# Moving the parts of keys and queries to their rows inside SBUF instead of through DRAM

### What does this kernel compute?

```python
def attn(x):                                   # x is layer-normed
    q, k, v = split(x @ w_attn + b_attn)       # 32 heads of 16
    scores = einsum('bqhd,bkhd->bhqk', q, k) / 16 + slopes * (key_pos - query_pos)
    p = softmax(where(causal, scores, -inf))
    return einsum('bhqk,bkhd->bqhd', p, v) @ w_proj + b_proj

def ffn(x):                                    # x is layer-normed
    return (silu(x @ w_gate.T) * (x @ w_up.T)) @ w_down.T

x = x + attn(layernorm(x))
x = x + ffn(layernorm(x))
```

### Which lines change?

Each part is sent straight from `k_part` or `q_part` to the partitions of every term that uses it, by one transfer of SBUF to SBUF for each term: six for the keys of a group and six for its queries, all issued by SyncE. ScalarE issues none of them now. Weight chunks 4 to 7 are issued after the transfers of groups 0 to 3, chunk 8 after chunk 7. ScalarE makes the parts of group 3 right after those of group 2, VectorE makes the rests of group 2 before the maxima and those of group 3 after the first two heads, and GpSimd does both groups' third parts before the low part of chunk 6.

```diff
@@ -42,7 +42,6 @@
 Q_TERM = (0, 1, 2, 0, 1, 0)
 K_TERM = (0, 0, 0, 1, 1, 2)
 TERMS = len(Q_TERM)
-K_ROWS = ((0, 3), (3, 2), (5, 1))
 ROW_X = TERMS * HD
 EXTRA = 5
 K_MAX = ROW_X + 1
@@ -99,8 +98,6 @@
 
 
 def kernel_body(nc, x_d, xo_d, w_d, bqk_d, bv_d, bp_d, mqk_d, mkq_d, ident_d, sel_d, qrows_d, krows_d, out_d):
-    stack_q = nc.dram_tensor("stack_q", [G, TERMS, P, OWN], BF16, kind="Internal").ap()
-    stack_k = nc.dram_tensor("stack_k", [G, TERMS, P, S], BF16, kind="Internal").ap()
     with ExitStack() as ctx:
         def sb(name, shape, dt=F32):
             return ctx.enter_context(nc.sbuf_tensor(name, shape, dt))
@@ -188,9 +185,8 @@
         part2_done = sem("part2_done")
         part3_dve = sem("part3_dve")
         part3_pool = sem("part3_pool")
-        q_stored = sem("q_stored")
-        k_stored = [sem(f"k_stored{i}") for i in range(3)]
-        stacked = [sem(f"stacked{g}") for g in range(G)]
+        k_moved = sem("k_moved")
+        q_moved = sem("q_moved")
         v_done = sem("v_done")
         v_copied = sem("v_copied")
         s_done = sem("s_done")
@@ -243,11 +239,12 @@
             part, rest = ((k_part, k_rest), (q_part, q_rest))[c]
             eng.tensor_tensor(part[:, 2, :], rest[:, :], part[:, 1, :], ALU.subtract).then_inc(done, 1)
 
-        def store_keys(eng, g, i):
-
-            r, m = K_ROWS[i]
-            eng.dma_start(stack_k[g, r:r + m].rearrange("r p s -> p r s"),
-                          k_part[:, i:i + 1, :].broadcast_to([P, m, S])).then_inc(k_stored[i], 16)
+        def move_part(eng, g, c, i):
+
+            part, stack, terms, done = ((k_part, k_st, K_TERM, k_moved), (q_part, q_st, Q_TERM, q_moved))[c]
+            for r in range(TERMS):
+                if terms[r] == i:
+                    eng.dma_start(stack[r * HD:(r + 1) * HD, g * HG:(g + 1) * HG, :], part[:, i, :]).then_inc(done, 16)
 
         def qk_bank(g, c):
 
@@ -314,24 +311,13 @@
 
             def stack(g):
 
-                heads = slice(g * HG, (g + 1) * HG)
-
-                def load_keys(i):
-                    r, m = K_ROWS[i]
-                    sp.wait_ge(k_stored[i], (g + 1) * 16)
-                    sp.dma_start(k_st[r * HD:(r + m) * HD, heads, :],
-                                 stack_k[g, r:r + m].rearrange("r (e h) s -> (r e) h s", h=HG)).then_inc(stacked[g], 16)
-
-                third_parts_made(sp, g, 0)
-                store_keys(sp, g, 2)
-                third_parts_made(sp, g, 1)
-                for r, m in K_ROWS:
-                    sp.dma_start(stack_q[g, r:r + m].rearrange("r p s -> p r s"), q_part[:, 0:m, :]).then_inc(q_stored, 16)
-                for i in range(len(K_ROWS)):
-                    load_keys(i)
-                sp.wait_ge(q_stored, (g + 1) * 48)
-                sp.dma_start(q_st[0:ROW_X, heads, :],
-                             stack_q[g].rearrange("r (e h) s -> (r e) h s", h=HG)).then_inc(stacked[g], 16)
+                for c in range(2):
+                    sp.wait_ge(part1_done, 2 * g + c + 1)
+                    move_part(sp, g, c, 0)
+                    sp.wait_ge(part2_done, 2 * g + c + 1)
+                    move_part(sp, g, c, 1)
+                    third_parts_made(sp, g, c)
+                    move_part(sp, g, c, 2)
 
             for t in range(TT):
                 sp.dma_start(x_tok[:, t, :], x_d[t]).then_inc(x_in[t], 16)
@@ -342,16 +328,16 @@
             load_chunk(1)
             load_chunk(2)
             load_chunk(3)
+            stack(0)
+            load_chunk(4)
             sp.dma_start(mask_qk[:, :], mqk_d).then_inc(mask_in, 16)
-            load_chunk(4)
+            stack(1)
             load_chunk(5)
-            stack(0)
+            stack(2)
             load_chunk(6)
-            stack(1)
+            stack(3)
             load_chunk(7)
-            stack(2)
             load_chunk(8)
-            stack(3)
             load_chunk(9)
             sp.dma_start(x1[:, :, :], xo_d.rearrange("t p d -> p t d")).then_inc(xo_in, 16)
             sp.dma_start(b_proj[:, :], bp_d.rearrange("(a d) -> a d", a=1).broadcast_to([P, D])).then_inc(xo_in, 16)
@@ -396,8 +382,8 @@
 
             low(3)
             third_parts(2)
+            third_parts(3)
             low(6)
-            third_parts(3)
             low(7)
             pool.wait_ge(xo_in, 32)
             for t in range(QT):
@@ -419,21 +405,11 @@
 
                 for c, (part, rest) in enumerate(((k_part, k_rest), (q_part, q_rest))):
                     act.wait_ge(qk_done, 2 * g + c + 1)
-                    if g and c == 0:
-                        for s in k_stored:
-                            act.wait_ge(s, g * 16)
-                    if g and c == 1:
-                        act.wait_ge(q_stored, g * 48)
+                    need(act, (k_moved, q_moved)[c], g * TERMS * 16)
                     act.activation(part[:, 0, :], qk_bank(g, c)[:, 0:part.shape[2]], ACT.Identity,
                                    bias=b_qk[:, (1 - c) * G + g:(1 - c) * G + g + 1]).then_inc(part1_done, 1)
-                    if c == 0:
-                        act.wait_ge(part1_done, 2 * g + 1)
-                        store_keys(act, g, 0)
                     act.wait_ge(rest_done, 2 * g + c + 1)
                     act.copy(part[:, 1, :], rest[:, :]).then_inc(part2_done, 1)
-                    if c == 0:
-                        act.wait_ge(part2_done, 2 * g + 1)
-                        store_keys(act, g, 1)
 
             def copy_values(t):
                 act.wait_ge(v_done, t + 1)
@@ -482,6 +458,7 @@
             parts(1)
             high(5)
             parts(2)
+            parts(3)
             act.wait_ge(small_in, 48)
             act.copy(sel[:, :, :, :], sel_raw[:, :, :, :]).then_inc(sel_cast, 1)
             act.wait_ge(zeroed, 4)
@@ -490,7 +467,6 @@
             copy_values(1)
             act.wait_ge(rows_in, 32)
             place_maxima(0)
-            parts(3)
             copy_values(2)
             high(7)
             copy_values(3)
@@ -631,14 +607,13 @@
             rests(0)
             low(4)
             rests(1)
+            rests(2)
             low(5)
             dve.wait_ge(mask_in, 16)
             for h in range(4 * AHEAD):
                 maxima(h)
-                if h in (2, 4):
-                    rests(2, (h // 2 - 1,))
-                if h in (8, 10):
-                    rests(3, (h // 2 - 4,))
+                if h in (0, 1):
+                    rests(3, (h,))
                 if h % 4 == 3:
                     maxima_parts(h // 4)
                 if h in (6, 10):
@@ -761,7 +736,8 @@
                 if t == 1 and h == 0:
                     pe.wait_ge(rows_in, 32)
                 if t == 1 and h % HG == 0:
-                    pe.wait_ge(stacked[h // HG], 64)
+                    pe.wait_ge(k_moved, (h // HG + 1) * TERMS * 16)
+                    pe.wait_ge(q_moved, (h // HG + 1) * TERMS * 16)
 
                 if t == 1:
                     before = h - 1 if h > ONE_BANK else h - 2
```

### What does the profiler show before the change?

The page is one execution under the profiler, slowest core; times in us unless marked ns, Lnnn a source line. Parts: engine busy times, 40 slices in busy tenths (PEclk is TensorE's granted clock), DMA queues, the critical chain, the costliest instruction groups (busy, mean ns, idle before and its releaser), DMA issues.

```text
span 182.8 us, 3064 instructions; the slowest of 8 cores (168.2 to 182.8 us)
## 1 busy us (share of the span) xinstructions
PE 162.9 (89%) x1170; PEld 123.4 (68%) x1170; DVE 109.7 (60%) x254; ACT 75.0 (41%) x120; POOL 48.6 (27%) x44
## 2 busy tenths in 40 slices
PE   7589980899999879939999999999999999999993
PEld 2168870676556436525666676856999999999981
DVE  3578550569999946897758986575743262441113
ACT  2076511503626653652537426216843544511110
POOL 1490040002335200397002273012722135500000
PEclk9957997598888866865788888888888888888888
DMA  7799975899999989907200306000174333000003
GB/s 149 245 317 169 216 198 152 189 354 182 305 242 217 330 203 275 310 18 232 105 1 4 116 23 210 0 0 4 34 255 170 118 116 116 0 4 0 0 0 115
DMA packets 14493, 26.01 MB, mean 142 GB/s; under 512 B 2475, under 2 KB 9419, under 8 KB 14091
## 3 DMA queue, kind: packets, MB, share of 16 engines
q1 hardware_dynamic: 10608, 22.62, 44.4%
q10 hardware_dynamic: 2944, 2.66, 4.9%
q0 software_dynamic: 928, 0.56, 2.5%
HBM read 20.85 MB, written 5.24 MB: 143 GB/s over the span
## 4 chain that ended last, share of the span: by engine, by line
PE 63%; DMA 17%; DVE 10%; ACT 4%; issue 2%; POOL 0%; SPq 0%; ACTq 0%; DVEq 0%
PE bank L696 23%; PE st_ps L696 11%; DMA stack_k<-k_part 11%; PE bank L817 7%; PE st_ps L801 5%; PE bank L774 5%; DMA q_st<-mt 3%; DMA pt<-x 3%; PE bank L713 3%; DVE bank L582 3%; PE st_ps L803 2%; DVE mparts L589 2%; DVE k_rest L567 2%; PE st_ps L898 2%; DVE mparts L591 1%
## 5 line engine op out<-in xcount | busy, mean ns | idle before, releaser
L299 POOL TENSOR_TENSOR w_lo<-w_raw,w_hi 128x1024 fp32r<-128x1024 f32 x14 | 33.9, 2432 | 51.0 <-ACT w_hi L416 32.6
L582 DVE CUSTOM_DVE_ANT_0 bank<-bank,mask_qk_sb 128x512 f32<-128x512 f32 x64 | 34.4, 577 | 9.0 <-PE bank L774 8.8
L455 ACT ACTIVATE pt<-st_ps 128x640 f32<-128x640 f32 x32 | 22.4, 704 | 27.9 <-PE st_ps L803 27.8
L416 ACT CAST w_hi<-w_raw 128x1024 fp32r<-128x1024 f32 x22 | 23.0, 1047 | 0.5
L801 PE MATMUL st_ps<-q_st,k_st 101*128 101x256 bf16 (+3 forms) x128 | 20.0, 260 | 2.0 <-DMA q_st<-mt 2.0
L774 PE MATMUL bank<-k_st,q_st 97*128 97x512 bf16 x64 | 19.8, 383 | 1.6 <-DVE mx L582 1.0
L696 PE MATMUL st_ps<-xT,w_hi 128*128 128x256 f32 x96 | 20.3, 306 | 0.0
L299 DVE TENSOR_TENSOR w_lo<-w_raw,w_hi 128x1024 fp32r<-128x1024 f32 x11 | 15.7, 1433 | 5.5 <-ACT w_hi L416 5.4
L801 PEld LDWEIGHTS st_ps<-q_st,k_st 101*128 101x128 bf16 x128 | 13.9, 111 | 7.3 <-issue 2.5
L696 PEld LDWEIGHTS st_ps<-xT,w_hi 128*128 128x128 f32 x96 | 17.4, 220 | 0.3 <-issue 0.2
L803 PE MATMUL st_ps<-mask_kq_sb,ident_b 128*128 128x64 bf16 x128 | 16.9, 210 | 0.0
(11 more groups left out here) (109 smaller groups left out, 272.0 us busy)
## 6 DMA issues: line engine op xcount, KB each, us to landing
w_raw<-weights SPq DMA_DIRECT2D x25, 512.0 KB, 4.6
stack_k<-k_part ACTq DMA_DIRECT2D x4, 384.0 KB, 8.5
k_st<-stack_k SPq DMA_DIRECT2D x4, 384.0 KB, 5.5
q_st<-stack_q SPq DMA_DIRECT2D x4, 384.0 KB, 6.6
pt<-x SPq DMA_DIRECT2D x4, 256.0 KB, 4.2
stack_k<-k_part ACTq DMA_DIRECT2D x4, 256.0 KB, 9.2
k_st<-stack_k SPq DMA_DIRECT2D x4, 256.0 KB, 4.8
stack_q<-q_part SPq DMA_DIRECT2D x4, 192.0 KB, 5.1
```

The lines of the kernel that those rows point to most:

```text
L299: eng.tensor_tensor(w_lo[:, n % SLOTS, :], w_raw[:, n % RAW, :], w_hi[:, n % SLOTS, :].bitcast(F32), ALU.subtract).then_inc(done, 1)
L416: act.copy(w_hi[:, n % SLOTS, :], w_raw[:, n % RAW, :]).then_inc(w_hi_done, 1)
L455: act.activation(pt_h[h % PT_RING], st_ps[h % 2][:, 0:ST_W], ACT.Exp, scale=1.0 / HD).then_inc(exp_done, 1)
L582: dve.tensor_tensor_reduce(out, out, mask_qk[:, S - n:S], 1.0, NEG, ALU.add, ALU.max, mx[:, h % 4, t:t + 1]).then_inc(maxed, 1)
```

### How fast was the old version?

| what | before |
|---|---|
| median of 3 runs | 177.46 us (176.98 to 182.59) |
| profiled execution's own time | 182.59 us |
| its span on the slowest core, core 0 | 182.8 us |
| spans of the eight cores | 168.2 to 182.8 us |
| PE busy | 162.9 us, 89% |
| DVE busy | 109.7 us, 60% |
| ACT busy | 75.0 us, 41% |
| POOL busy | 48.6 us, 27% |
| DMA | 26.01 MB, of it HBM read 20.85 MB, written 5.24 MB |
| chain that ended last | PE 63%, DMA 17%, DVE 10%, ACT 4% |

### What was expected?

The prediction took a chain through single key and query part buffers to bound the kernel before the first shifted scores: maxima ending near 64 us instead of 58, some 2 of these 6 us back, so +4 us, 181.5 us, range 175 to 189.

### What happened to the run time?

Change in run time: +7.9%.

| what | before | after |
|---|---|---|
| median | 177.46 us | 190.02 us (189.34 to 191.59) |
| ratio to before | | 1.079, 95% interval 1.071 to 1.087 |
| profiled execution's own time | 182.59 us | 190.07 us |
| spans of the eight cores | 168.2 to 182.8 us | 185.0 to 188.3 us |
| core 3, span | 169.3 us | 188.3 us |

The change made the kernel slower by 7.9%. In some runs a few cores are granted a lower clock, as in the profile of before (in the mean 0.80 on core 0, 0.95 on core 3), and the ratios are of undisturbed runs alone, so they are not the quotients of the medians. Core 3 is therefore compared for where the time went. It ends 19.0 us later, and its first shifted score is already 20.4 us later, so all of it is lost ahead of that point. Core 3 is the latest of the eight after: their first shifted scores start at 57.0 to 61.8 us before and at 74.3 to 77.8 us after.

What follows compares the result with a forecast made beforehand.

Steps and rivals of the forecast that it cites:

- the direction: Whole kernel: slower was given 0.50, within 2% 0.33, faster 0.17; +4 us, to 181.5 us.
- the chain's three links: Before the first shifted scores: 12 issues ahead of chunk 4, its cast before parts of group 1, rests 3 before maxima.
- about 12.5 us a turn: Key part to next group's: 6.5 us to last issue, 4.6 chunk landing, 1.05 cast; nothing won; parts 2 near 43 us.
- Landings of 3 to 5 us: Group 3 waits for group 2's moves, which land in 3 to 5 us: keys near 50 us, queries 53 us.
- my sum: Before the first shifted scores: turns, landings and ten heads of maxima with their parts end near 64 us, before at 58.
- Ten heads at 1 us each: After group 3's parts: ten heads of maxima at about 1 us, two 577 ns operations a head with its gaps.
- Some 2 us come back: At the moved maxima: of the 6 us lost some 2 return, as they no longer meet a full DMA queue.
- The rival on the risk side: Stacking transfers: moves into 16 partitions each may run slower than the stores did; no size or chance of its own.

### Why the prediction had the direction and missed the size

**Main cause.** The kernel got slower because of where weight loads and work were put, not because of the transfers. Chunks 4 and 5 are issued behind the twelve transfers of groups 0 and 1, ScalarE casts each before it makes the next group's parts, and those parts start the next twelve transfers. The value products wait for the end of that chain through the low part of chunk 5, and the maxima through VectorE's rests of groups 2 and 3, which now stand ahead of nearly all of them. With loads and order put back and the transfers kept the kernel took 1.003 times the time before (0.993 to 1.012); with the loads alone put back it took 1.036 times, so the first step back and the second are each about half of the loss; with the order alone put back it took 1.123 times, so that order is worth having only where the loads are early; with the transfers taken back and loads and order kept it took 1.107 times. Turning a single link around, the cast of chunks 4 and 5 behind the parts, brought 1.079 down to 1.028 (1.013 to 1.044).

**Direction and the chain's three links: right.** I said that twelve issues would stand ahead of each chunk, that ScalarE would cast it before the next parts, and that group 3's rests would hold the maxima back. All three stand in the chain after. I did not have the value products' wait for the low part of chunk 5, for which TensorE idled 8.9 us until 53.28 us.

**The step that failed: "about 12.5 us a turn".** A turn runs from one group's key part to the next group's. The sum was 6.5 us to the last of twelve issues, 4.6 us to land the chunk behind them, 1.05 us to cast it; that is 12.2 us, said as about 12.5. On core 3 the turns took 17.1 us (17.38 to 34.44) and 14.3 us (to 48.71). The last issue ended 10.2 and 8.2 us after the key part, not 6.5: I had priced an issue at 0.5 us by three query stores of group 1 that took 1.54 us, but the three of group 0 had taken 2.33 us, 0.78 us each. The new ones took 0.58 us in the median, 9.4 us for the twelve of group 0 and 7.5 us for those of group 1. The 4.6 us for the chunk were a median over all 25; behind transfers it was 5.86 and 5.01 us. So parts of group 2 came at 48.7 us where I had 43.

**Landings of 3 to 5 us, also too short.** The parts of group 3 wait for the transfers of group 2. The nearest row, a load into the key stack, had 5.5 us, and the key transfer waited for took 5.63 us. The key parts of group 3 came at 58.3 us where I had 50, the query parts at 61.2 us where I had 53. Turns and landings together are 8 to 9 us of the 14 that I was short at the first shifted score of core 3 (77.8 us, where my sum had 64).

**Copy time, put at nothing.** Under the terms of a turn lies one that the sum did not have, the DMA engines' time for the transfers themselves. The twelve of a group write 1.18 MB; at the 133 GB/s at which such transfers ran alone with full engines that is an estimate of 8.9 us. With the query transfers issued by ScalarE the chunk went out 5.9 us earlier and landed only 1.2 us earlier, and no run came below the 190.02 us of the full change. So the turn is not made of issues alone. "DMA: Bandwidth & Descriptors" of the Trainium skill, section "Issuing engines are not separate DMA queues", says that a second issuing engine saves only the time to issue; the run agrees.

**Ten heads at 1 us each: too small.** From the last rest of group 3 (61.7 us) to the twelfth maximum (76.2 us) it took 14.6 us, 3.6 more than my sum. TensorE sets the pace there, not VectorE. Four value products stand beside the scores of each head. They took 1.71 us for each of the first two heads, which came 2.5 and 2.4 us apart; later they took 0.93 us, and most heads came 1.3 us apart. The windows of core 3 from 59 to 67 us, after and before, show the clock; columns are the stretch, its length, busy us of TensorE, its weight loads, VectorE, ScalarE and GpSimd, PEclk, DMA share and GB/s:

```profile
59.00:67.00 8.00, 6.17 (x17) 4.09 (x18) 6.37 (x21) 3.54 (x6) 3.79 (x3) 0.57 1.10 169
```

```profile
59.00:67.00 8.00, 7.09 (x80) 4.53 (x81) 7.65 (x30) 5.50 (x8) 1.19 (x1) 1.00 1.02 230
```

After, TensorE had just idled 8.9 and 3.7 us, and its granted clock was 0.57, near its lower level of 1.2 GHz; before, it was 1.00. I had no term for that.

**"Some 2 us come back": they did not.** I expected moved maxima to land sooner with 4.6 MB less to move. The one in the chain took 6.80 us at 77.57 us (core 3), where one had taken 6.21 us at 58.94 us (core 0). The key and query transfers were over by then: the last was issued by 66.94 us, and their kind landed within 5.3 us in the median. What the move met was loads. Chunks 7 to 9 were issued together at 66.98 us, behind the last transfers, and five chunks and 768 KB of `x` and bias were issued or landing between 66 and 86 us. That points to the place of the loads again; no run changed it alone. Over the whole span, too, bytes were the wrong measure: packets of the two hardware queues of SyncE and ScalarE took 49.3% of the DMA engines' time before (44.4% and 4.9%) and 49.3% after (49.2% and 0.1%), though 4.7 MB were gone.

**The rival on the risk side: half true.** I named moves into 16 partitions that run slower than the stores. By rate they do: while they ran alone the engines were full at 133 GB/s, against 237 GB/s in a stretch before in which stores, loads back and a chunk ran together (32 to 38 us, core 0). The Trainium skill, in "SBUF — State Buffer", section "Door 1: The DMA port swizzle", says that a transfer's bandwidth depends on how many of the 16 ports its partitions reach; by its table 16 partitions in a row reach 4, which gives an estimate of 109 GB/s for one such transfer. The measured 133 GB/s for several in flight agrees with it roughly, but no run here changed the destination alone. It is not the cause of the 7.9%: with the transfers alone changed, the time stayed.

### What carries over to other kernels?

Before a load is moved behind other work in an in-order queue, follow it to the end: who waits for it, what stands behind that wait on the same engine, and whether that work in turn releases the queue. Such a ring makes a load that was free into the pace of the stage. Judge a DMA change by the engine time of its packets, not by its bytes, and test the route and the sequence apart when one diff changes both.

### What did the runs show that was not expected?

- Halving the bytes of the stacking left the DMA engines' busy share at 49.3%; a packet of the transfers inside SBUF was recorded with 107 ns in the mean, one of the key stores to DRAM with 47 ns, with other queues beside it.
- An issue on SyncE took 0.55 us or more for a transfer of SBUF to SBUF with 128 rows, 0.58 us in the median. For a key store or a chunk it had taken 0.33 to 0.45 us before in that stage; behind the new transfers a chunk's issue took 0.57 us too.
- Two changes of sequence interact: with the transfers there in all three, the new place of the loads cost 12.3%, the new order of the engines 3.6%, and both together 7.9%.
